# Graph attention: a chunk's logits and weights are turned three and two units later, with the logits in two halves

**Trace summary.** The page is one execution under the profiler, slowest core; times in us unless marked ns, Lnnn a source line. Parts: engine busy times, 40 slices in busy tenths (PEclk is TensorE's granted clock), DMA queues, the critical chain, the costliest instruction groups (busy, mean ns, idle before and its releaser), DMA issues. The chain is left out here.

```text
span 2261.0 us, 43098 instructions
## 1 busy us (share of the span) xinstructions
PE 1881.3 (83%) x9344; PEld 1587.5 (70%) x9345; DVE 1530.6 (68%) x3518; ACT 1186.3 (52%) x2733; POOL 1352.6 (60%) x1263
## 2 busy tenths in 40 slices
PE   2995889999989989998999998538878099999994
PEld 1774777777777877777777777327667088888883
DVE  5885899998999998998998999893566201111110
ACT  2553667666766666766666766425456032233231
POOL 3337777777777777777777776390037624444442
PEclk9998999999999999999999999758855599999997
DMA  7667777777777777777777775345025656666665
GB/s 210 227 246 243 231 224 231 226 233 219 226 229 228 223 229 221 228 227 225 226 230 215 232 230 163 108 138 188 7 97 169 136 156 142 143 144 141 142 144 141
DMA packets 259359, 430.73 MB, mean 191 GB/s; under 512 B 46025, under 2 KB 130872, under 8 KB 259180
## 3 DMA queue, kind: packets, MB, share of 16 engines
q1 hardware_dynamic: 156320, 227.87, 32.4%
q0 software_dynamic: 66272, 154.09, 28.0%
q10 hardware_dynamic: 36716, 48.20, 6.7%
HBM read 365.32 MB, written 71.10 MB: 193 GB/s over the span
## 5 line engine op out<-in xcount | busy, mean ns | idle before, releaser
L820 POOL DMA_INDIRECT ring<-xl_rows,a_idx x928 | 945.1, 1018 | 289.9 <-issue 245.6
L1137 PE MATMUL a_f_ps<-a_xr_w,a_hot_n 128*128 128x256 f32 x1856 | 533.6, 369 | 134.9 <-DMA ring<-xl_rows,a_idx 102.9
L1139 PE MATMUL a_f_ps<-ring,ident 128*128 128x256 f32 x1856 | 559.5, 383 | 0.0
L1137 PEld LDWEIGHTS a_f_ps<-a_xr_w,a_hot_n 128*128 128x128 f32 x1856 | 339.1, 192 | 259.4 <-issue 147.3
L1150 PE MATMUL a_o_ps<-ring,a_hot_e 128*128 128x264 f32 x1856 | 493.5, 391 | 1.3 <-DVE ring L1022 1.0
L1150 PEld LDWEIGHTS a_o_ps<-ring,a_hot_e 128*128 128x128 f32 x1856 | 350.7, 192 | 58.5 <-issue 2.9
L1004 DVE SCALAR_TENSOR_TENSOR a_pos<-a_f_ps,att_cols 128x512 f32<-128x512 f32 x464 | 315.1, 679 | 65.3 <-PE a_f_ps L1139 63.9
L1014 DVE TENSOR_REDUCE a_lg<-a_pos 128x8 f32<-128x512 f32 x464 | 315.4, 680 | 25.3 <-PE a_sm_ps L1160 24.6
L1959 POOL DMA_INDIRECT acc_rows<-ring,x_idx x112 | 175.3, 1566 | 260.6 <-DMA acc_rows<-ring,x_idx 132.8
L1022 DVE TENSOR_TENSOR ring<-ring (+1 forms) x464 | 316.4, 682 | 1.2 <-ACT ring L929 1.2
L894 ACT ACTIVATE a_far_e<-iota_row,a_near_rel 128x128 f32<-128x128 f32 x928 | 294.7, 388 | 1.3
(11 more groups left out here) (323 smaller groups left out, 2081.9 us busy)
## 6 DMA issues: line engine op xcount, KB each, us to landing
a_xr_w<-xr_rows SPq DMA_DIRECT2D x464, 256.0 KB, 4.1
a_rel_bc<-rel_rows ACTq DMA_DIRECT2D x116, 256.0 KB, 4.6
x_w<-in_L_ffn_W_dram SPq DMA_DIRECT2D x56, 512.0 KB, 4.3
ring<-xl_rows,a_idx POOLq DMA_INDIRECT x928
ring<-disp_rows SPq DMA_DIRECT2D x56, 257.0 KB, 2.7
xr_rows<-xr_parts SPq DMA_DIRECT2D x50, 256.0 KB, 2.1
xl_rows<-xl_sb SPq DMA_DIRECT2D x50, 132.0 KB, 1.7
j_xl<-xl_rows SPq DMA_DIRECT2D x25, 264.0 KB, 2.8
```

Of the source, the lines that this page charges most:

```text
L820: nc.gpsimd.indirect_dma_start(xl_e[:, p * T + 2 * h + u, :], None, k.xl_rows, bass.IndirectOffsetOnAxis(ap=idx[:, p, 2 * h + u:2 * h + u ...
L1137: nc.tensor.matmul(f_ps[:, h % FS, u, :], hot_n[:, j % 2, 2 * g + u, :], xr_w[:, h % XR, a, :].bitcast(F32R), start=(a == 0), stop=False)
L1139: last = nc.tensor.matmul(in_heads(f_ps[:, h % FS, u, :]), k.ident[:, :], heads_of(xl_e[:, p * T + 2 * h + u, :])[:, :, 0:C], start=False, ...
```

**Old kernel.**

| what | us |
|---|---|
| median of three runs | 2264.33 |
| profiled execution, its own time | 2263.07 |
| span of the profile | 2261.0 |
| TensorE matmuls busy | 1881.3 (83%) |
| VectorE busy | 1530.6 (68%) |
| GpSimd busy | 1352.6 (60%) |
| ScalarE busy | 1186.3 (52%) |
| first to last gather (attention) | 173.9 to 1400.4 |

**Task.**

```python
xl = (x @ W_l).reshape(n, H, C)          # n = 6250, H = 4, C = 64
xr = (x @ W_r).reshape(n, H, C)
feat = xl[src] + xr[dst]
feat = jnp.where(feat >= 0, feat, 0.2 * feat)
logits = jnp.einsum('ehc,hc->eh', feat, att)
seg_max = jax.ops.segment_max(logits, dst, num_segments=n)
ex = jnp.exp(logits - seg_max[dst])
seg_sum = jax.ops.segment_sum(ex, dst, num_segments=n)
alpha = ex / (seg_sum[dst] + 1e-16)
out = jax.ops.segment_sum(alpha[:, :, None] * xl[src], dst, num_segments=n)
```

**Modification.** TensorE turns a chunk's logits behind unit 4 of the next chunk in place of unit 1, and its weights behind unit 8 in place of unit 6. `lg` gets two halves, used by chunks of even and odd number, and VectorE's first reduce of a chunk waits for the turn of the chunk before the last one in place of the last one. VectorE's softmax parts stay behind its units 1, 2 and 3.

```diff
-        lg = sb("a_lg", [P, H, T])
+        lg = sb("a_lg", [P, 2, H, T])
...
-                def logits_of(c, h, sums):
+                def logits_of(c, h, into_lg, sums):
...
                     if h == 0:
-                        wait_past(dve, rows_done, c)
-                    nc.vector.tensor_reduce(lg[:, :, 2 * h:2 * h + 2].rearrange("p h t -> p t h"),
+                        wait_past(dve, rows_done, c - 1)
+                    nc.vector.tensor_reduce(into_lg[:, :, 2 * h:2 * h + 2].rearrange("p h t -> p t h"),
...
                     if isinstance(c, int):
...
+                        into_lg = lg[:, c % 2]
                     else:
                         odd = word // WORD_HALF
+                        into_lg = lg[:, bass.ds(odd, 1)].rearrange("p o h t -> p (o h) t")
...
-                            logits_of(c, h, sums)
+                            logits_of(c, h, into_lg, sums)
...
-                def turn_logits(cc):
+                def turn_logits(cc, pp):
...
-                    nc.tensor.matmul(lgr_ps, lg[:, :, :].rearrange("p h t -> p (h t)"), k.ident[:, :], start=True, stop=False)
+                    nc.tensor.matmul(lgr_ps, lg[:, pp].rearrange("p h t -> p (h t)"), k.ident[:, :], start=True, stop=False)
...
-                        if softmax_in(c) and h == 1:
-                            turn_logits(c - 1)
-                        if softmax_in(c) and h == 6:
+                        if softmax_in(c) and h == 4:
+                            turn_logits(c - 1, (p + 1) % 2)
+                        if softmax_in(c) and h == 8:
                             turn_weights(c - 1)
```

**Effect.** The edit cost 1.0% of the run time.

The changed kernel takes 2285.84 us (median; 2282.36 to 2290.24) against 2262.96 us for the kernel before beside it: a ratio of 1.0101, 95% interval 1.0089 to 1.0112. That is 22.9 us slower and above the predicted range. The profiled execution took 2289.38 us, with a span of 2287.6 us, so between the two profiles there are 26.6 us to explain.

The account below looks back on a forecast made before the run. The prediction took GpSimd's gathers to set the pace where the change acts. From 2264.3 us it took off 0 for steady state and added 2.5 and 1 us behind the last gather: 2268 us, range 2259 to 2284.

Parts of the forecast that it names:

- GpSimd sets the pace: Attention stage: 928 gathers at 1.32 us each including the gap, hardly ever waiting for a slot; 32 last 42.3 us.
- VectorE's new wait: First softmax scan, for the logits' turn behind unit 4: 4.8 us late, once, then spent in 3.7 us idle per chunk.
- GpSimd should not notice: steady state about 0 us: Gathers in steady state: each reuses a slot whose sum TensorE made six units earlier, so about 0 us change.
- the weights' turn about 1 us behind the last gather: Drain: at unit 8 the weights' turn also awaits one more VectorE message and a 1.05 us TensorE sum, about 1 us later.
- VectorE 2.5 us late: Drain behind the last gather: VectorE enters some 2.5 us later, an estimated part of the 4.8 us not caught up.
- The prediction's way to a faster kernel: Gathers: engines no longer tied at unit 1, each gather 0.01 us shorter, about 2256 us; chance of faster 0.14.
- Its way to 2290 us: Attention chunks: the new wait exceeds 3.7 us in each of 28 chunks, reaching 2290 us; chance of slower 0.43.

**Why the prediction was wrong.**

The prediction was 2268 us, 2259 to 2284; the changed kernel takes 2285.84 us against 2262.96 us.

**What held: GpSimd sets the pace.** The prediction took GpSimd's 928 gathers of rows as what paces the attention. It issues them with a gap of 0.30 us behind each, before and after, and hardly ever waits for a slot. In the profiles the stretch from first to last gather grew by 27.1 us, from 1226.5 to 1253.6 us, and the span by 26.6. VectorE's new wait, for logits that TensorE now turns later, was estimated at 4.8 us the first time, to be spent afterwards out of the 3.7 us that VectorE idles per chunk of 16 units. It measured 4.1 us per chunk (119.5 us over 29), a little more than that idle time, and it did not stop GpSimd: the gaps between gathers came to 289.9 us before and after.

**The step that failed: "GpSimd should not notice: steady state about 0 us".** It treated a gather as a fixed 1.32 us with its gap and asked only whether GpSimd must wait. But a gather that starts while VectorE's message multiply runs (it scales gathered rows by their softmax weights) lasts up to 1.49 us in place of 0.957, and how often and how long gathers are held depends on when VectorE multiplies. This is the main cause of the outcome: gathers were busy 972.1 us after and 945.1 before, 27.0 us more, with the gaps unchanged. Both inputs of that multiply lie in SBUF, the on-chip memory. With a reduce of the same length and one input in its place (the softmax weights left out of the sums), gathers took 958 ns on average, and the changed kernel fell from 2285.84 to 2217.9 us with its late turns as they were. So VectorE's wait does not set the length of a chunk there, with longer gathers only filling the time: the wait was left in, and the time fell.

The held time accounts for the stretch of gathers in every variant. Held time is the gathers' busy time less 928 x 0.957 = 888.1 us; "us" is the median of the runs, the other columns come from one profile each:

| kernel | us | first to last gather | held | difference |
|---|---|---|---|---|
| before | 2262.96 | 1226.5 | 57.0 | 1169.5 |
| changed | 2285.84 | 1253.6 | 84.0 | 1169.6 |
| two halves of the logits alone | 2261.06 | 1222.8 | 53.2 | 1169.6 |
| halves, weights turned at 8, logits at 1 | 2274.51 | 1240.2 | 71.0 | 1169.2 |
| halves, weights turned at 8, logits at 2 | 2274.59 | 1241.1 | 71.9 | 1169.2 |
| changed, VectorE also waits for TensorE in units 8 to 13 | 2262.91 | 1221.5 | 51.9 | 1169.6 |
| changed, multiply with one input | 2217.9 | 1175.6 | 0.5 | 1175.1 |
| before, multiply with one input | 2205.89 | 1171.2 | 1.6 | 1169.6 |

The last column is the gathers at 0.957 us each plus GpSimd's gaps. It is 1169 to 1170 us in all but one, so there the gaps did not change and only the holds did. In that one GpSimd does wait, 5.5 us.

**Why late turns bring more holds.** Before, VectorE waits in small pieces for TensorE, which waits for gathers (the activation L1004, the accumulation L1034; us, times, longest):

```profile
DVE a_pos L1004 <- PE a_f_ps L1139: 63.9, 51, 15.2
DVE acc L1034 <- PE a_o_ps L1150: 32.0, 58, 1.4
```

These 63.9 us in the activation and 32.0 in the accumulation fall for the most part in units 9 to 15 of a chunk; there 5 to 9 of 25 multiplies in most units hold a gather. After the change nearly all VectorE's idle time falls in units 1 and 6, and it runs units 7 to 15 without a wait, most of them in 2.13 us. Two units are then 4.26 us, and three gathers with one hold of 0.47 are 3 x 1.26 + 0.47 = 4.25 us: the two engines fall into step, near the longest hold. In the profile of the changed kernel, units 8, 9, 11, 13 and 15 hold a gather in each of 25 chunks, and units 10, 12 and 14 in none. When one wait was added that lets VectorE follow TensorE in units 8 to 13, held time fell to 51.9 us and the kernel took 2262.91 us, though both turns stayed late. In these runs, then, what decides is where in the chunk VectorE idles, and not that the turns come late. That the equality of 4.26 and 4.25 us is what locks the engines is argued from these numbers; no run tested it by itself.

**Which part costs.** The two halves of the logits alone: 2261.06 us, no difference. With the weights' turn at unit 8 added: 2274.51 us. The logits' turn at 4 on top brings the rest; alone it was not run. The prediction gave the weights' turn about 1 us behind the last gather and nothing before it. It takes 12: VectorE's multiply then waits 90.6 us for ScalarE in unit 6 and runs freely behind it, and held time goes from 53.2 to 71.0 us.

**The other terms.** Behind the last gather the prediction had VectorE 2.5 us late and the weights' turn 1 us later still. The last gather came 26.5 us later than before, the last subtraction of the softmax 28.0 us, so 1.5 us late; the last weights' turn stood 2.6 us behind it in place of 1.2, so 1.4 us later still. But this was caught up: the last accumulation came 27.1 us later (1439.8 to 1466.9), and of the 3.5 us 0.6 was left. The prediction's way to a faster kernel, gathers shorter by 0.01 us each, named the right mechanism, gathers changing their length, with the wrong sign and a third of the size (0.03). Its way to 2290 us was near the result for the wrong reason: a wait of more than 3.7 us per chunk was to hold the pace up. The wait did come to 4.1 us, but GpSimd's gaps stayed at 289.9 us, and the loss lies in the gathers' own length.

The maximum of 1473 ns against a median of 957 in the kernel before had shown the holds already. The Trainium skill's rule that a VectorE instruction with two inputs in SBUF contends with a GpSimd instruction that reads SBUF ("SBUF — State Buffer", "Who interferes with whom") points to them, and the trace agrees with it: 202 of 202 gathers that started 0.06 to 0.45 us into the multiply were held. The same section's report that `tensor_tensor` did not stall a DMA points the other way, and the trace does not bear it out for these gathers.

**Still open.** Which multiples of the two engines' periods lock, and at what depth of hold, was not worked out beforehand. The run with one more wait still locks, at a shallower hold; that it would fall back to the old time was not foreseen, and its last accumulation comes 45.2 us behind the last gather in place of 39.4. With the one-input multiply in both kernels the late turns still cost 12.0 us, of which GpSimd waits 5.5 us and 6 us come behind the last gather: with shorter gathers the turns' waits would count after all.

**What to carry to other kernels.**

When one engine sets the pace and its instructions have a maximum well above their median, find out what overlaps the long ones before calling any other engine's waiting free: a change that adds no wait to the pace-setter can still shift two engines into a phase where one holds the other. Compare busy time per instruction first, then idle time. Idle time that comes in small pieces and follows the pace-setter can be worth more than the same idle time in one piece, and a wait added in the right place can save time: here one took 2285.84 to 2262.91 us.

**What the runs showed of the hardware that was not expected.**

GpSimd's indirect gather, 0.957 us alone, is held by a VectorE `tensor_tensor` with both inputs in SBUF when it starts inside it: it then lasts up to 1.49 us, and in the two profiles all 362 gathers that started 0.06 to 0.45 us into one were held. The multiply is not held in turn: of 281 that started in the first 0.9 us of a gather, none took more than 0.72 us. A VectorE reduce of the same length and one input holds none to speak of: 0.5 us over 928 gathers. The two engines can lock in phase so that the same units collide in 25 of 25 chunks.
